# Head features multiplied with the targets as columns, and normalisers and source rows spread by DMA

### What does this kernel compute?

```python
hW = jnp.einsum('bnd,hde->hbne', x, W)
s1 = jnp.einsum('hbnd,hd->hbn', hW, a1)
s2 = jnp.einsum('hbnd,hd->hbn', hW, a2)
e = s1[..., :, None] + s2[..., None, :]
e = jax.nn.leaky_relu(e, ALPHA)
e = jax.nn.softmax(e, axis=-1)
att = jnp.where(adj > 0, e, jnp.float32(NEG_BIG))
out_h = jax.nn.sigmoid(jnp.einsum('hbnm,hbmd->hbnd', att, hW))
out = jnp.einsum('hbnd,h->bnd', out_h, avg_w[0]) + avg_b[0]
```

### What does the change do?

- The products of a head have the weighted features as the stationary operand and the tile as the moving one, in two halves of 512 targets. They come out features by targets, the form that the projection takes; transpose and copy go. The products for `off` are changed in the same way.
- The scale now lies along the columns. VectorE turns the 128x8 scale with a 32x32 transpose, four DMAs store it to DRAM, one loads it as a row on all partitions (512 KB). Two multiplications and two additions of 128x512 on VectorE replace eight operations of 128x128.
- The exponentiated source rows of a graph's eight heads are made once, stored, and each is spread by a DMA (512 KB) into one of three row buffers. Only the first head's row is made as before.
- The scale of head m - 1 is made after tile 6 of head m, its weighting stands after tile 3 of head m + 1, its projection on TensorE after group 5 of head m. The sign sums move from groups 3 and 7 to 2 and 6 (1 and 4 in the last head).

```diff
-SIGNS_AT = ((3, T - 1), (3, T - 2))
+SIGNS_AT = ((2, 6), (1, 4))
+WORK_AT, SCALE_AT, PROJECT_AT = 3, 6, 5
+ROWS = 3
...
+            def store_row_exps(b):
+                sp.wait_ge(row_exps_ready, b + 1)
+                sp.dma_start(row_exps_d[b], src_rows[:, b, :]).then_inc(row_exps_out, 16)
+                sp.wait_ge(row_exps_out, 16 * (b + 1))
+            def spread_row(m):
+                b, hd = batch_of(m), head_of(m)
+                wait_row_free(sp, m)
+                sp.dma_start(r_row[:, m % ROWS, :], row_exps_d[b, hd:hd + 1].to_broadcast([P, N])).then_inc(row_in[m % ROWS], 16)
+            def spread_scale(m):
+                i = m - FIRST_HEAD
+                sp.wait_ge(scale_ready, i + 1)
+                for quad in range(QUADS):
+                    sp.dma_start(scales_d[i, :, quad * SQ:(quad + 1) * SQ],
+                                 scale_t[quad * SQ:quad * SQ + T, :]).then_inc(scale_out, 16)
+                sp.wait_ge(scale_out, 16 * QUADS * (i + 1))
+                wait_for(sp, acc_read, 2 * (m - 1))
+                row = scales_d[i:i + 1].rearrange("o t p -> o (t p)")
+                sp.dma_start(scale_row[:, i % 2, :], row.to_broadcast([P, N])).then_inc(scale_in[i % 2], 16)
+            store_row_exps(0)
+            spread_row(FIRST_HEAD + 1)
+            spread_row(FIRST_HEAD + 2)
+            for m in range(FIRST_HEAD, LAST_HEAD + 1):
+                spread_scale(m)
+                if m == FIRST_HEAD + 4:
+                    store_row_exps(1)
+                if m + 3 <= LAST_HEAD:
+                    spread_row(m + 3)
...
-                nc.vector.scalar_tensor_tensor(tiles[:, k, :], r_row[:, m % 2, :], q_j, mask[:, k, :], ALU.max,
+                nc.vector.scalar_tensor_tensor(tiles[:, k, :], r_row[:, m % ROWS, :], q_j, mask[:, k, :], ALU.max,
...
-                nc.vector.reciprocal(scale[:], minus_den[:]).then_inc(head_recip, 1)
+                if i == 0:
+                    dve.wait_ge(scale_zero, 1)
+                nc.vector.reciprocal(scale[:, 0:T], minus_den[:]).then_inc(head_recip, 1)
                 dve.wait_ge(head_recip, 2 * i + 2)
+                wait_for(dve, scale_out, 16 * QUADS * i)
+                nc.vector.transpose(scale_t[:], scale[:]).then_inc(scale_ready, 1)
+            def head_work(m):
+                i, b = m - FIRST_HEAD, batch_of(m)
+                dve.wait_ge(scale_in[i % 2], 16 * (i // 2 + 1))
                 dve.wait_ge(off_ready, 2 * (b + 1))
-                wait_for(dve, work_turned, 2 * i)
-                for it in range(T):
-                    if m in EARLY_TARGETS and it == 0:
+                wait_for(dve, projected, 2 * i)
+                for half in range(2):
+                    if m in EARLY_TARGETS and half == 0:
                         dve.wait_ge(sums_early, early_index(m) + 1)
-                    elif it == EARLY_TARGETS.get(m, 0):
+                    else:
                         dve.wait_ge(tile_used, T * (m + 1))
-                    last = nc.vector.scalar_tensor_tensor(work[:, it, :], acc(m, it, 0, D), scale[:, it:it + 1],
-                                                          off[:, b, it, :], ALU.mult, ALU.add)
-                    if it % TH == TH - 1:
-                        last.then_inc(acc_read, 1)
-            def finish(m):
-                if is_head(m):
-                    finish_head(m)
-                else:
-                    finish_masked(m)
+                    ns = slice(half * HALF, (half + 1) * HALF)
+                    nc.vector.tensor_tensor(work_t[:, ns], acc_t(m, half), scale_row[:, i % 2, ns],
+                                            ALU.mult).then_inc(acc_read, 1)
+                    dve.wait_ge(acc_read, 2 * m + half + 1)
+                    nc.vector.tensor_tensor(work_t[:, ns], work_t[:, ns], off_t[:, b, ns], ALU.add).then_inc(work_ready, 1)
...
-                    if k == T - 2 and m > FIRST_HEAD:
-                        finish(m - 1)
+                        finish_masked(FIRST_HEAD - 1)
+                    if k == WORK_AT and m > FIRST_HEAD + 1:
+                        head_work(m - 2)
+                    if k == SCALE_AT and m > FIRST_HEAD:
+                        head_scale(m - 1)
...
-            finish(LAST_HEAD)
+            head_work(LAST_HEAD - 1)
+            head_scale(LAST_HEAD)
             weigh(LAST_HEAD - 1)
-            for k in range(EARLY_SOURCES, T - 1):
+            tile(l2_a, EARLY_SOURCES)
+            head_work(LAST_HEAD)
...
+            def row_exps(b):
+                act.wait_ge(src_rows_read, 2 * (b + 1))
+                act.wait_ge(clamp_turned, b + 1)
+                nc.scalar.activation(src_rows[:, b], src_rows[:, b], ACT.Relu, bias=clamp_t[0:H, b, 0:1],
+                                     scale=-1.0).then_inc(rows_clamped, 1)
+                act.wait_ge(rows_clamped, b + 1)
+                nc.scalar.activation(src_rows[:, b], src_rows[:, b], ACT.Exp, bias=bias_r[0:H],
+                                     scale=-RISE).then_inc(row_exps_ready, 1)
...
+                if head:
+                    for half in range(targets.start // TH, targets.stop // TH):
+                        last = nc.tensor.matmul(acc_t(m, half), v[:, m % 2, k, 0:D], tiles[:, k, half * HALF:(half + 1) * HALF],
+                                                start=(k == 0), stop=(k == T - 1))
...
-                for it in range(TH * half, TH * half + TH):
-                    for jt in range(T):
-                        for part in range(2):
-                            last = nc.tensor.matmul(aux_b[:, (it % TH) * D:(it % TH + 1) * D],
-                                                    mask_off[:, jt, it * P:(it + 1) * P], h_part[:, part, jt, :],
-                                                    start=(jt == 0 and part == 0), stop=(jt == T - 1 and part == 1))
+                for jt in range(T):
+                    for part in range(2):
+                        last = nc.tensor.matmul(aux_b, h_part[:, part, jt, :], mask_off[:, jt, half * HALF:(half + 1) * HALF],
+                                                start=(jt == 0 and part == 0), stop=(jt == T - 1 and part == 1))
...
-            def turn_work(m):
-                i = m - FIRST_HEAD
-                wait_for(pe, tanh_ready, 2 * i)
-                for it in range(T):
-                    if it % TH == 0:
-                        pe.wait_ge(acc_read, 2 * m + it // TH + 1)
-                    last = nc.tensor.transpose(aux_a[:, it // TH, (it % TH) * P:(it % TH + 1) * P], work[:, it, :], ident[:])
-                    if it % TH == TH - 1:
-                        last.then_inc(work_turned, 1)
             def project(m):
                 i, hd = m - FIRST_HEAD, head_of(m)
                 if i == 0:
                     pe.wait_ge(heads_loaded, 48)
+                    pe.wait_ge(src_rows_read, 2)
+                wait_for(pe, tanh_ready, 2 * i)
...
-                        if k <= 1 and FIRST_HEAD < m < LAST_HEAD:
-                            source(m + 1, k)
...
-                        if k == 4 and i > 0:
+                                sign_sums(m, 4 * (k == SIGNS_AT[m == LAST_HEAD][1]) + j)
+                        if k == PROJECT_AT and i > 0:
...
-                            turn_work(m - 1)
-                        if k == 6 and i > 0:
...
-                    if m == LAST_HEAD + 1 and k == 0:
-                        turn_work(LAST_HEAD)
+                        score_rows(0)
+                    if m == LAST_HEAD + 1 and k == 2:
```

More of the change, by code:

```diff
@@ L50 @@
 HEAD_MAPS = B * H
+SQ = 32
+QUADS = P // SQ
 TURN_AT = (4, T - 1, 0)
@@ L135, in gat_stack @@
         adj_rows = tiles[:].bitcast(INT32)
-        r_row = sb("r_row", [P, 2, N])
+        r_row = sb("r_row", [P, ROWS, N])
         v = sb("v", [P, 2, T, V1])
@@ L166, in gat_stack @@
         off = sb("off", [P, B, T, D])
+        off_t = off[:].rearrange("p b t d -> p b (t d)")
         w_out = off[:].rearrange("p b t d -> p (b t) d")[:, 0:W_HEADS + H, :]
@@ L171, in gat_stack @@
         high, minus_den = sb("high", [P, T]), sb("minus_den", [P, T])
-        scale = sb("scale", [P, T])
+        scale, scale_t = sb("scale", [P, SQ]), sb("scale_t", [P, SQ])
+        scale_row = sb("scale_row", [P, 2, N])
+        row_exps_d = nc.dram_tensor("row_exps_d", (B, H, N), FP32, kind="Internal").ap()
+        scales_d = nc.dram_tensor("scales_d", (B * H, T, P), FP32, kind="Internal").ap()
         ps = ctx.enter_context(nc.psum_tensor("ps", [P, 8, HALF], FP32))
@@ L190, in acc, with acc_t, src_rows_ps @@
         def acc(m, it, lo, hi):
-            if is_head(m):
-                return ps[:, 2 * (m % 2) + it // TH, (it % TH) * D + lo:(it % TH) * D + hi]
             banks = MASKED_BANKS[m]
             return ps[:, banks[it // 3], (it % 3) * V1 + lo:(it % 3) * V1 + hi]
+        def acc_t(m, half):
+            return ps[:, 2 * (m % 2) + half, :]
+        def src_rows_ps(b, half):
+            return ps[0:H, ((4, SUMS_BANK), (4, 5))[b][half], :]
```

(130 more changed lines are left out.)

84 lines of the change are left out of this document (23 added, 61 removed).

### What did one profiled run look like?

The page is one execution under the profiler, slowest core; times in us unless marked ns, Lnnn a source line. Parts: engine busy times, 40 slices in busy tenths (PEclk is TensorE's granted clock), DMA queues, the critical chain, the costliest instruction groups (busy, mean ns, idle before and its releaser), DMA issues.

```text
span 530.7 us, 11564 instructions; the slowest of 8 cores (526.8 to 530.7 us)
## 1 busy us (share of the span) xinstructions
PE 469.9 (89%) x4952; PEld 458.2 (86%) x4952; DVE 411.7 (78%) x778; ACT 264.0 (50%) x329; POOL 68.8 (13%) x69
## 2 busy tenths in 40 slices
PE   1468868899999999999999999999999998863896
PEld 1368867699998999999999999999999997853896
DVE  1549988969898998757977969977777683977774
ACT  0441602357667476475676576677576513261200
POOL 1124380100110000000000010000000402343230
PEclk9859989899999999999999999999999999997799
DMA  4930000000000000000000000000000000000011
GB/s 110 257 141 0 1 1 1 1 3 1 1 3 2 1 1 1 2 1 2 2 2 1 1 1 2 2 1 2 1 1 2 2 1 0 1 2 0 1 41 41
DMA packets 6515, 8.49 MB, mean 16 GB/s; under 512 B 704, under 2 KB 5184, under 8 KB 6464
## 3 DMA queue, kind: packets, MB, share of 16 engines
q1 hardware_dynamic: 5776, 6.82, 4.4%
q10 hardware_dynamic: 688, 0.93, 0.6%
HBM read 6.70 MB, written 1.05 MB: 15 GB/s over the span
## 4 chain that ended last, share of the span: by engine, by line
PE 66%; issue 12%; DVE 6%; POOL 4%; ACT 1%; POOLq 0%; DVEq 0%
PE ps L1165 46%; PE ps L1270 4%; PE ps L1245 4%; PE ps L1205 3%; PE ps L1259 2%; POOL addend L323 1%; DVE tiles L535 1%; DVE h L474 1%; PE ps L1221 1%; PE ps L1102 1%; PE ps L1120 1%; POOL rstd L299 1%; PE ps L1194 1%; ACT sign L981 1%; PE ps L1188 1%
## 5 line engine op out<-in xcount | busy, mean ns | idle before, releaser
L1165 PE MATMUL ps<-v,tiles 128*128 128x128 f32 (+1 forms) x2816 | 348.0, 281 | 17.9 <-DVE tiles L535 14.2
L1165 PEld LDWEIGHTS ps<-v,tiles 128*128 128x128 f32 x2816 | 335.6, 196 | 23.2 <-DVE tiles L535 14.5
L535 DVE SCALAR_TENSOR_TENSOR tiles<-r_row,batch_cols,mask_gt 128x1024 f32<-128x1024 f32 x128 | 157.9, 1279 | 9.8 <-ACT r_row L967 5.5
L981 ACT ACTIVATE sign<-r_row,batch_cols 128x1024 bf16<-128x1024 f32 x128 | 137.6, 1137 | 8.0 <-issue 7.9
L299 POOL TENSOR_TENSOR rstd<-var_eps,minus_half 128x8 f32<-128x8 f32 x8 | 16.9, 2118 | 236.3 <-DVE var_eps L462 222.0
L535 DVE SCALAR_TENSOR_TENSOR tiles<-r_row,q,mask_gt 128x1024 f32<-128x1024 f32 x32 | 43.7, 1397 | 3.8 <-ACT r_row L893 3.7
L989 ACT ACTIVATE work_t<-ps 128x1024 f32<-128x1024 f32 x15 | 15.4, 1024 | 46.7 <-PE ps L1259 46.7
L613 DVE SCALAR_TENSOR_TENSOR work<-ps,scale,off 128x128 f32<-128x128 f32 x128 | 34.6, 343 | 4.6 <-PE ps L1165 4.1
L996 ACT ACTIVATE z<-ps 128x1024 f32<-128x1024 f32 x15 | 15.4, 1025 | 37.3 <-issue 32.8
L1270 PE MATMUL ps<-w_heads,work_t 128*128 128x128 f32 x256 | 31.4, 276 | 0.3 <-ACT work_t L1005 0.3
L474 DVE TENSOR_SCALAR h<-x_all,mom,rstd 128x128 f32<-128x128 f32 x56 | 22.1, 506 | 12.1 <-POOL rstd L299 12.1
(11 more groups left out here) (127 smaller groups left out, 396.8 us busy)
## 6 DMA issues: line engine op xcount, KB each, us to landing
tiles<-adj_t_in SPq DMA_DIRECT2D x8, 512.0 KB, 12.3
x_all<-x_in SPq DMA_DIRECT2D x2, 512.0 KB, 9.9
out<-x_all SPq DMA_DIRECT2D x4, 256.0 KB, 2.3
off<-w_out_in ACTq DMA_DIRECT2D x1, 704.0 KB, 7.6
w_heads<-w_in_in SPq DMA_DIRECT2D x1, 512.0 KB, 13.4
w_wide<-w_in_in ACTq DMA_DIRECT2D x1, 192.0 KB, 7.7
a_cols<-a_in ACTq DMA_DIRECT2D x1, 11.0 KB, 9.1
avg_w<-avg_w_in SPq DMA_DIRECT2D x1, 4.0 KB, 12.4
```

Source lines behind the costliest of these rows:

```text
L535: nc.vector.scalar_tensor_tensor(tiles[:, k, :], r_row[:, m % 2, :], q_j, mask[:, k, :], ALU.max, ALU.mult).then_inc(tile_ready, 1)
L981: nc.scalar.activation(sign[:, k, :], r_row[:, m % 2, :], ACT.Sign, bias=batch_cols[:, b, MINUS_Q, k, hd:hd + 1]).then_inc(sign_ready, 1)
L1165: last = nc.tensor.matmul(acc(m, it, 0, width), tiles[:, k, it * P:(it + 1) * P], v[:, m % 2, k, 0:width], start=new_bank, stop=(k == T - ...
```

### How long did it take before?

| | |
|---|---|
| time, median of 3 runs (range) | 532.56 us (531.53 to 532.66) |
| profiled execution: its time, its span | 532.47 us, 530.7 us |
| TensorE matmul busy | 469.9 us (89%) |
| VectorE busy | 411.7 us (78%) |
| ScalarE busy | 264.0 us (50%) |
| TensorE busy from 140 to 400 us, inside the heads | 259.35 of 260 us |
| VectorE busy in that stretch | 215.99 us |
| ScalarE busy in that stretch | 169.37 us |
| granted clock of TensorE in that stretch | 1.00 |
| DMA share in that stretch | 0.01 |

### Faster or slower?

The kernel now needs 0.86% more time.

The changed kernel takes 537.20 us (median of 4 runs, 536.52 to 538.01), the kernel before beside it 532.61 us: a ratio of 1.0086, 95% interval 1.0067 to 1.0104. It is slower by 4.6 us, under 1%, yet clear of the noise. Now and then a run shows a lower clock on the cores of one die and takes 25 to 44 us longer; such runs are left out of every ratio and interval here, though not of the medians. The profiled executions have spans of 535.7 and 530.7 us.

What follows compares the result with a forecast made beforehand. TensorE's instruction stream was taken to set the time in the sixteen heads. From 532.6 us, 24 saved there and 4 lost at their start and end gave 512.6, say 512 us, 8 in 10 between 503 and 528.

Steps and rivals of the forecast that it cites:

- What comes off TensorE: Sixteen heads: transposes (0.91 us), source-row products (about 0.3) and 0 to 0.07 us per product group save 1.2 to 1.8 us a head.
- The round trip of the scale: Each head, between scale and weighting: store and load through DRAM take 7 to 8 us, inside about 9 us.
- the way in which I saw the kernel ending slower: Scale transfers overrun their 9 us by 2 to 3 us in every head, projection waits: 545 us; slower given 0.15.
- it still fits, with little room: VectorE in each head: about 16.4 us of work, claimed to fit under 17.4 to 18 us.
- The 24 us that the prediction had put down for the heads: Saving over the sixteen heads from less TensorE work, 19 to 29 us, entered as 24 us.
- Behind the heads: Last head, path to the next layer: scale round trip and later projection lose about 3 us.
- The start of the heads: Where the heads begin: 1 us lost.

### Why was the prediction wrong?

It said 512 us, faster, and the kernel takes 537.2 us against 532.6. Point by point:

**What comes off TensorE: right.** The sum had 1.2 to 1.8 us a head for the transposes (0.91), the spreading of the source row (0.3) and wider products (0 to 0.07 in each of eight groups). An undisturbed head went from 19.17 to 17.30 us, 1.87 us, a little above the range. From start to start the transposes took 0.88 us, the two source-row products 0.44, for which the forecast had read no row, and a group of products went from 1.81 us on average to 1.74: together 1.9 us. The forecast had read 1.88 us a group from a duration, which counts the last instruction's end, and not from start to start; the difference that it expected was right at its upper end.

**The round trip of the scale: right.** Forecast 7 to 8 us for store and load, inside about 9 us from the scale to the weighting. Measured: the scale is turned at 266.16 us, four stores are issued by 267.48, the load goes out at 269.64 and lands about 3.9 us later, some 7.4 us in all; the weighting follows at 275.31, 9.15 us after the scale. With the round trip left out of 14 of 16 heads the head products took 338.1 us, against 337.9 with it. So the way in which I saw the kernel ending slower, an overrun of the transfers, did not happen either.

**VectorE: this step failed.** The prediction added up VectorE's work in a head (16.4 us, under 17.4 to 18) and took "it still fits, with little room" for an answer. The load was even lower, 15.90 us in the undisturbed head of 17.30 us. But work per head says whether VectorE keeps up; it doesn't say when the piece that TensorE waits for is done. The change put the weighting of head m - 1 behind tile 3 of head m + 1 and let TensorE project it after group 5 of head m. Tile 3 can be written only when TensorE has finished group 3 of head m, so between its release and the projection there are two groups (3.4 us) for one tile and the first half of the weighting (2.6 us). The trace shows 0.6 us to spare where the kernel before had 6.7 us. The eight tile buffers had been the reserve from which side work was paid; after the change six of them are spoken for.

Five heads in which VectorE does something else then stop TensorE. The norm of layer 2 (6.4 us with its wait for GpSimd) led to a wait of 5.12 us, that of the second graph in layer 1 to 3.91, the ReLU for which VectorE waited on TensorE to 3.88, the column maximum to 2.04, the splitting of the features to 1.70. The last head adds 2.05 us, behind VectorE's wait of 6.68 us for the next layer's source row. The waits for the weighting sum to 18.7 us, where TensorE's waits from 110 to 430 us were 1.4 us in all before.

**The clock: not in the prediction.** The granted clock was 1.00 from 120 to 400 us before. After, it fell to 0.50 at five of the six waits and stayed there 3 to 6 us into the work that followed; sixteen instructions of the projection took 3.60 to 3.75 us in place of 1.95 behind four of them. From 120 to 380 us the mean clock was 0.96 of full, which is about 10 us of clock lost (0.04 x 260), some 8 us of it while TensorE had work (summed over rows of one microsecond). The Trainium skill, in "TensorE: Matmul & The Clock Gate", section "HAM oscillation — how this bites in real kernels", describes this pattern: a wait, then matmuls at half rate, whose extra cost is half of the time spent so. With that, the trace agrees: behind the wait of 3.91 us the clock stayed at 0.50 for 6.8 us, TensorE worked in 5.0 of them and lost 2.5 us.

**The main cause of the measured outcome** is thus the place of the projection against VectorE's lead. As the change was made, TensorE's busy time in the head products fell by 19.4 us, but its idle time rose from 3.6 to 24.0 us. With the projection moved from group 5 to group 7 and nothing else changed, the kernel took 508.26 us: 28.9 us less than with the change as it was made, and 24.0 us less than before. The waits for the weighting fell from 18.7 to 2.1 us (16.6 us). In the stage of the head products TensorE's idle time fell by 17.3 us in all, and its busy time with the same instructions by 8.7 us, as the half-clock stretches between 120 and 380 us went; these two make up the 26.1 us by which the head products got shorter. With the projection left at group 5 but three pieces of VectorE, each of which waits for other work, moved behind the weighting, the kernel took 522.62 us: the two waits of TensorE in those places (3.88 and 2.04 us) were gone, those behind the norms stayed. The 24 us that the prediction had put down for the heads are there once the lead is (336.9 to 311.8 us); without it the heads gained nothing (337.9).

**Behind the heads: 3 us forecast, 5.4 us measured.** The last head's projection stands after group 2 of the next map. TensorE waited 4.32 us for the normed features, against 1.56 before, and went on with a mean clock of 0.83 from 440 to 460 us, against 1.00. Counted from the end of the head products, the transposes of these features start 3.1 us later than before, the path that the forecast had priced, and the products behind them 4.9 us later: the clock, which it had not priced, came on top. Moving the other projections left this stage as it was (106.8 us). That the later place does it was read from the order of the trace, and not tested alone.

**The start of the heads: 1 us forecast as lost, 1.3 us gained.** TensorE reached its first head product at 91.2 us against 92.5 on the slowest cores, and at 87.5 against 90.2 at the median of the eight. No run tested why.

### What carries over to other kernels?

When two engines pass work both ways through a ring of buffers, write down for each hand-over how far the producer must be ahead of the consumer, in buffers, and how many microseconds are left over; an average load below 100% says nothing about it. Take the side work of the busiest heads or layers into that count, not the undisturbed one, and put pieces for which the producer itself has to wait behind the piece that the consumer needs next. A wait of TensorE is to be priced with the clock behind it: here 16.6 us less waiting for the weighting went with head products 26.1 us shorter.

### What did the runs show of the hardware?

- The clock fell at waits as short as 2.0 us: TensorE stopped at 375.1 us, started at 377.15, and the clock was 0.66 from 377 to 378 and 0.50 from 378 to 380 us. In the last of the heads the clock fell at a wait of 2.05 us, with three of 0.43 to 0.69 us just ahead of it. At the wait of 1.70 us (198.9 to 200.59) it stayed at 1.00. At the wait of 3.88 us (154.2 to 158.09) it was 1.00 to the wait's end and fell when TensorE was at work again.
- Four float32 instructions of 512 columns took about 1.74 us (6.95 us for sixteen, from 264.15 to 271.10), the sixteen instructions of 128 columns before 1.79 us, or 1.87 behind the sign sums (3.57 us for two groups, from 261.50 to 265.07); so wider is only about 0.07 us a group better.
- Loading one row of 4 KB onto 128 partitions (512 KB) landed in 3.9 us (the medians of the eight cores, which all make such loads, are 3.9 to 4.4 us), and with some 54 GB/s a core in the heads VectorE was not seen to slow down: a tile took 1281 ns, before 1279 ns.
